# One strided query load split into two plain ones, in a gated attention and expert kernel

**Profiler page.** One profiled execution on the slowest core, in us unless ns is written; L12 is line 12 of the kernel. 1 busy time (PEld: TensorE's weight loads), 2 busy tenths in 40 slices (PEclk: granted clock), 3 DMA queues, 4 the chain that ended last, 5 costly groups with the idle time before them and its releaser, 6 DMA issues.

```text
span 358.4 us, 8601 instructions
## 1 busy us (share of the span) xinstructions
PE 241.7 (67%) x3119; PEld 176.4 (49%) x3119; DVE 206.5 (58%) x676; ACT 145.1 (40%) x249; POOL 113.4 (32%) x168
## 2 busy tenths in 40 slices
PE   1876626150799198498498497599995304999990
PEld 0442324130577165365365364465663204999990
DVE  3899908430777259259259268368434450566761
ACT  2545405000256145055155154155762202778760
POOL 6498941100100103003303304204534620254543
PEclk9995855655589679679679799589997555899997
DMA  6205748244205106005114113100791152223310
GB/s 184 28 16 176 151 150 189 71 104 128 70 6 112 41 11 115 30 19 109 55 27 104 54 39 98 48 4 5 238 318 36 44 162 76 62 79 107 90 47 10
DMA packets 37745, 30.58 MB, mean 85 GB/s; under 512 B 11512, under 2 KB 33789, under 8 KB 36872
## 3 DMA queue, kind: packets, MB, share of 16 engines
q1 hardware_dynamic: 35624, 26.34, 28.6%
q0 software_dynamic: 1504, 3.17, 2.7%
q10 hardware_dynamic: 576, 0.53, 0.5%
HBM read 19.91 MB, written 10.18 MB: 84 GB/s over the span
## 4 chain that ended last, share of the span: by engine, by line
DMA 27%; PE 25%; DVE 17%; SPq 16%; issue 7%; POOL 4%; DVEq 2%; ACT 1%; POOLq 0%; ACTq 0%
DMA QQ<-q_scr 18%; SPq L367 8%; PE ps_all L1186 4%; PE ps_all L1242 4%; PE ps_all L1219 3%; PE ps_all L1399 3%; DMA QQ<-shift 3%; SPq L357 3%; SPq L376 2%; DVE top L856 2%; DVE w L814 2%; DVE probs L797 2%; DMA probs<-xs_scr 2%; DMA xs_scr<-rcd,slot 2%; PE ps_all L1408 2%
## 5 line engine op out<-in xcount | busy, mean ns | idle before, releaser
L856 DVE TENSOR_REDUCE top<-ps_all 128x7 f32<-128x448 f32 x128 | 73.3, 618 | 70.5 <-PE ps_all L1190 69.7
L662 ACT ACTIVATE probs<-ps_all 128x896 f32<-128x896 f32 x64 | 58.5, 916 | 78.5 <-PE ps_all L1211 77.6
L1186 PE MATMUL ps_all<-K,QQ 100*64 100x128 bf16 (+3 forms) x512 | 52.7, 319 | 52.3 <-DMA QQ<-q_scr 39.5
L1186 PEld LDWEIGHTS ps_all<-K,QQ 100*64 100x64 bf16 x512 | 26.8, 136 | 62.6 <-DMA QQ<-q_scr 40.9
L531 POOL TENSOR_TENSOR y_sb<-yn 128x128 f32<-128x128 f32 x16 | 7.3, 456 | 129.6 <-DVE yn L886 129.6
L1219 PE MATMUL ps_all<-QQ,K 100*64 100x256 bf16 (+3 forms) x512 | 37.9, 259 | 13.2 <-DVE shift L876 13.2
L595 POOL DMA_INDIRECT out<-probs x23 | 22.6, 983 | 39.4 <-DVE probs L1100 37.8
L1219 PEld LDWEIGHTS ps_all<-QQ,K 100*64 100x64 bf16 x512 | 22.6, 121 | 24.7 <-DVE shift L876 13.5
L1190 PE MATMUL ps_all<-causal,ident_bf 128*64 128x128 bf16 x256 | 33.9, 260 | 0.0
L1211 PE MATMUL ps_all<-ident_bf,causal 128*64 128x128 bf16 x256 | 31.0, 240 | 0.0
L1085 DVE TENSOR_TENSOR probs<-ps_all,cols 128x512 f32<-128x512 f32 x23 | 15.9, 692 | 23.6 <-PE ps_all L1399 23.1
(11 more groups left out here) (172 smaller groups left out, 447.4 us busy)
## 6 DMA issues: line engine op xcount, KB each, us to landing
QQ<-q_scr SPq DMA_DIRECT2D x8, 416.0 KB
q_scr<-w SPq DMA_DIRECT2D x16, 192.0 KB, 2.9
probs<-xs_scr SPq DMA_DIRECT2D x23, 129.0 KB, 2.1
QQ<-q_scr SPq DMA_DIRECT2D x8, 256.0 KB
w<-in_w SPq DMA_DIRECT2D x1, 2048.0 KB, 10.1
k_scr<-w SPq DMA_DIRECT2D x8, 192.0 KB, 4.4
K<-k_scr SPq DMA_DIRECT2D x8, 192.0 KB
x_sb<-in_x SPq DMA_DIRECT2D x4, 256.0 KB, 4.3
```

The costliest lines, as they stand in the source:

```text
L662: act.activation(probs[:, k, :].rearrange("p (a t) -> p a t", a=2)[:, :, 0:BW], pb(2 + 2 * (k % 2), 2).rearrange("p (a t) -> p a t", a=2)[ ...
L856: dve.tensor_reduce(top[:, j, 7 * i:7 * i + 7], pb(at[i])[:, 0:BW].rearrange("p (g k) -> p g k", k=64), AX_X, ALU.max).then_inc(s_red, 1)
L1186: pe.matmul(pb(bank)[rows, col:col + 64 * (u + 2)], q[:, 64 * u:64 * u + 64], k[:, 0:64 * (u + 2)], start=(col == 0), stop=False, skip_gro ...
```

**Timings so far.**

| what | value |
|---|---|
| time, median of 2 runs | 362.03 us (361.81 to 362.25) |
| the profiled execution: time, span | 360.27 us, 358.4 us |
| busy PE, DVE, ACT, POOL | 67%, 58%, 40%, 32% of the span |
| mean granted TensorE clock | 0.79 of full |
| chain that ended last, by engine | DMA 27%, PE 25%, DVE 17%, SyncE's queue 16% |
| of it, transfers into `QQ` from `q_scr` | 18% |
| transfers `QQ<-q_scr` | 8 of 416 KB, 8 of 256 KB, 8 of 128 KB |

**Task.**

```python
xn = layernorm(x)
att  = where(causal, (q @ k.T) * scale, -inf)      # q, k, v from xn
attc = (qc @ kc.T) * scale                         # qc from xn, kc, vc from ctx
y = softmax(att) @ v + softmax(attc) @ vc
x = x + tanh(g_xattn) * (y @ Wp + bp)
xn = layernorm(x)
idx = argmax(xn_routed); gate = max(softmax(xn @ Wr + br))
h = relu((xn * ln_g + ln_b) @ W1[idx] + b1[idx])
x = x + tanh(g_ffn) * gate * (h @ W2[idx] + b2[idx])
```

**Modification.** The two query transfers with two or one piece of each type (`n` of 2 and 1) read, before, a source of the form [2, 8n, 4096], whose outermost dimension is the type (self, cross). Each of them becomes two transfers of the form [8n, 4096], one for each type: 16 and 16 rows, 8 and 8 rows, of 8 KB each. The transfer with all pieces (52 rows) stays as it was. `NLQ`, the number of query transfers that a load is counted by, goes from 3 to 5.

```diff
-        NLQ, NLK = 3, 6
+        NLQ, NLK = 5, 6
 ...
                 for to, skip, n in RUNS:
-                    if n == 3:
-                        src = q_scr[b].rearrange("r h t -> r (h t)")
-                    else:
-                        src = q_scr[b, 0:NR].rearrange("(y i d) h t -> y i d (h t)", y=2, i=3)[:, 0:n].rearrange(
-                            "y i d f -> y (i d) f")
-                    rows = 2 * D * n + (2 * NS if n == 3 else 0)
-                    sp.dma_start(QQ[to:to + rows, b % RING].rearrange("r h t -> r (h t)"), src).then_inc(s_ldq, 16)
+                    sides = [(0, NR + 2 * NS)] if n == 3 else [(3 * D * y, D * n) for y in range(2)]
+                    for at, rows in sides:
+                        sp.dma_start(QQ[to:to + rows, b % RING].rearrange("r h t -> r (h t)"),
+                                     q_scr[b, at:at + rows].rearrange("r h t -> r (h t)")).then_inc(s_ldq, 16)
+                        to += rows
```

**Estimate beforehand.** The prediction took the landing of each load to bound the kernel where the change acts. It took 23 us off in the loop, 9 us ahead of it and 5 us by TensorE's clock: 362 - 37 = 325 us, 80% range 313 to 340.

**Effect.** Faster: a run takes 8.6% less time than it did.

The changed kernel takes 331.7 us (330.42 and 332.98 us) against 362.03 us before: a ratio of 0.9145, 95% interval 0.9064 to 0.9226, so 30.3 us less.

The account below looks back on a forecast made before the run.

Parts of the forecast that it names:

- The plateau is two DMA engines: End of each load: two transfers with outermost dimension 2 put 384 KB on one or two engines, 7.1 us at 55 GB/s.
- The landing of each load bounds the loop: In the loop, TensorE waits for each load's last query transfer; one round is about 16.6 + 9.9 = 26.5 us.
- 0.61 after every gap: TensorE's clock after each wait in the loop; a shorter wait should give back 1 us a round, 5 us.
- The net gain per load, 4.6 us: Each of five loads in the loop gets 4.6 us shorter, 23 us together.
- 5.1 us off for the bytes: In each load, 384 KB spread over 8 to 16 engines at 200 GB/s take 2.0 us instead of 7.1.
- 0.5 us net for two more issues: In each load, two added issues cost about 0.7 us each, partly offset by overlap with the key transfers.
- Ahead of the loop, 9 us: Load 1 and the shift rows queued behind load 2 lie in series on the chain; 4.5 us off each.
- The forecast's 37 us: Total predicted saving for the whole kernel, from 362 to 325 us.
- The way to a time that isn't faster, 372 us: Plateau belongs to the unchanged 52-row transfer, and seven loads on the chain pay for more issues; slower had chance 0.03.
- 1.4 us a load for two more issues: Cost of the added issues in each of seven loads on the chain, in the case reaching 372 us; slower 0.03.

**Why the prediction was right, and what was mis-sized.**

**The plateau is two DMA engines, and the change removes it: right.** The forecast read the last 7 us of each load, a tenth of the engines busy at 55 GB/s, as two of sixteen engines carrying 384 KB, because the source's outermost dimension was 2. This is the main cause of the 30.3 us. With four transfers whose sources again have an outermost dimension of 2 the kernel took 363.1 us, as before, and the plateau of 55 GB/s was back; with 4 it took 340.1 us with a plateau of 109 GB/s; with only two transfers, but 32 and 16 rows outermost (the first rows of the scratch, not the ones that the scores need), it took 318.5 us with none. Neither the number of transfers nor the separate runs of rows explain these. The Trainium skill, "DMA: Bandwidth & Descriptors", section "Why a DMA increments its semaphore by 16 and not by 1", states the rule: the number of engines is the largest one up to 16 that divides the slowest dimension, other than 1, of both sides. By that rule the old transfers get 2 engines, and the new ones 16 and 8; the traces agree, for 2 and 4 by the rate (27 GB/s an engine in both), and for 2, 4, 8 and 16 by the arrivals at the semaphore that counts the query transfers, 3, 5, 9 and 16 for a transfer, of which one comes ahead of the data in all but the last.

**The landing of each load bounds the loop: right.** Rounds fell from 25.8 to 21.8 us on average. Of these 4.0 us, 3.2 are the load itself (first issue to landing, mean of four loads, 16.4 to 13.15 us), and 0.8 the rest of the round, in which TensorE has less of its work at the lower clock: in one round before, behind a gap of 6.2 us with hardly any TensorE work, the mean granted clock was 0.61, in one after, behind 3.4 us, 0.79, mixtures of the levels 1.2 and 2.4 GHz. Other rounds differ (0.58 to 0.69 before, 0.64 to 0.79 after), and behind another gap of 3.3 us after the change it was 0.64, so that the length of the gap alone doesn't set the clock behind it. The forecast took 0.61 after every gap and had 1 us for the gain.

**The net gain per load, 4.6 us: mis-sized, 3.2 measured.** The forecast took 5.1 us off for the bytes and added 0.5 us net for two more issues; both terms were too favourable. Without the two issues, with two plain transfers, a load landed 12.05 us after its first issue (mean of the same four loads), 4.3 us sooner than before and not 5.1. With the four transfers of the change it was 13.15 us, so that cutting them cost 1.1 us and not 0.5.

In the times that is 13 us of the 44 us that two plain transfers gain (362.55 to 318.51 us). By the profiles the last load landed 10.9 us later after the change than with two plain transfers: 2.2 us of it ahead of the loop, 4.4 us in the landings of four loads, 3.1 us in the rest of their rounds, where TensorE's mean granted clock was 0.64 to 0.79 for 0.66 to 1.00, and 1.2 us in the last load. The number of issues alone doesn't explain the 1.1 us: with one issue more, the 32 rows cut in two, the kernel took 321.1 us, and with the 16 rows cut in two 317.1 us. Nor does the time of the issues: a third query issue of 1.82 us in one load after the change, for 0.41 us in most, left its landing at 13.0 us. What makes the 1.1 us, the two cuts together or the choice of the rows that are read, is open.

**Ahead of the loop, 9 us: close, 10.9 us.** The first load of the loop is issued at 96.69 for 107.61 us. Load 1 began 3.5 us sooner (52.48 for 55.96 us) and landed 12.5 us after its first issue for 16.6 us; from load 2's first issue to the landing of the shift rows queued behind it, it was 14.1 us for 16.9 us. These three make 10.4 us. The forecast counted loads 1 and 2 alone, 4.5 us each; they gave 4.1 and 2.8 us. The 3.5 us of the earlier start were not in it: load 0 landed that much sooner (47.90 for 51.38 us), and in all eight traces load 1 began 4.3 to 4.8 us after that landing. So the 9 us came out close in part by luck.

**The sum.** 10.9 us ahead of the loop, 16.2 us in four rounds, and 3.6 us in the landing of the last load make 30.7 us by the last landing. The profiled executions then lose 3.6 us behind it (130.6 us before, 134.2 us after), in code that the change doesn't touch. It took 127.5 to 134.4 us in the eight profiles of this study, and longest (134.4) in the run with four transfers of outermost dimension 2, whose time was that of the kernel before; so it is put down to variation between executions, which no run here tests by itself. That the two profiled spans differ by 27.2 us and the median times by 30.3 us goes with it. The forecast's 37 us, less 8 us too much in the loop, plus 2 us ahead of it, give the measured 30.3 us within 1 us. The forecast was thus right by its cause, and nearer in its sum than in its terms, since an error of 8 us was in part made up by one of 2 us.

**The way to a time that isn't faster, 372 us: it did not come.** It needed the plateau to belong to the unchanged transfer of 52 rows. That transfer is the same in all runs, and the plateau came and went with the other ones. Its other half, 1.4 us a load for two more issues on the chain, wasn't there either while two engines set the landing: four transfers of outermost dimension 2 took 363.1 us. After the change, with no plateau to hide it, the cut into four cost 1.1 us a load against two plain transfers, which is most of those 1.4 us, by a cause that is open.

**What to carry to other kernels.**

Read the end of a load, not its mean rate: a long stretch in which the DMA engines are one or two tenths busy at a constant rate was here a transfer that sat on two or four engines; look for a small outermost dimension on either side and put the rows there. The first step brings most: with four engines for two a load landed 2.8 us sooner, with the 16 and 8 of the change 3.2 us. Then try how few transfers the layout allows: the split into four brought 30 us, and two plain transfers, which need a layout in which the wanted rows are adjacent, brought 44 us here with rows that are not the wanted ones. How much of these further 13 us such a layout would keep is not measured. While two engines set the landing, later issues were hidden by it; without the plateau the cut into four showed.

**What the runs showed of the hardware.**

One DMA engine moved rows of 8 KB at 27 GB/s, whether two or four of them were at work. SyncE's issue of a query transfer took 0.27 to 0.47 us for a plain run of 8 to 32 rows, and 0.58 to 0.65 us for one in two or four separate runs; single plain issues of 1.5 to 1.95 us occurred. A transfer of outermost dimension 2, 4, 8 and 16 made 3, 5, 9 and 16 arrivals at its semaphore, and one of 52 rows 14, which is one for each engine and, below 16 engines, one early one. And the price of cutting the same bytes into more plain transfers didn't follow the number of transfers: one cut more cost nothing clear of noise (317.1 and 321.1 us for 318.5 us), two cuts, with other rows, 13 us.
